# First graph convolution: the shift row added by VectorE instead of GpSimd

## The diff under test

The three additions of the shift row leave GpSimd, which now issues gathers only. VectorE adds the shift to a node tile right before it centres the tile, and to the edges' rows in `X1S`, after the addition of `XSL`. The load of the next `XSL` slab waits for the addition of `XSL` as before; the counts of the semaphore are renumbered.

```diff
         def s_row_at(n, part):
-            return 5 * n + {"scaled": 1, "x1": 2, "sum": 3, "mean": 4, "xc": 5}[part]
+            return 6 * n + {"scaled": 1, "added": 2, "x1": 3, "sum": 4, "mean": 5, "xc": 6}[part]
...
                 def load_src(n, j):
-                    need(sp, s_row, s_row_at(n - 2, "x1"))
+                    need(sp, s_row, s_row_at(n - 2, "added"))
...
                 for h in (1, 0):
                     for k in range(K):
                         gather(E2G[j][:, k, h, :], e2, eidx[:, NG - 2 - 2 * n + h, 1, k:k + 1], c_g[j])
-                for half in range(2):
-                    t, u = tile_at(n, j, half, 0)
-                    pool.wait_ge(s_nl[u], 16 * (t // 8 + 1))
-                    pool.tensor_tensor(X1[u][:, :, :], X1[u][:, :, :], bnrow[:, 1:2, :].to_broadcast([P, R, C]), ALU.add).then_inc(s_n1, 1)
-                pool.wait_ge(s_xsl[n % 2], 16 * (n // 2 + 1))
-                pool.tensor_tensor(XSL[n % 2][:, :, :], XSL[n % 2][:, :, :], bnrow[:, 1:2, :].to_broadcast([P, 2 * K, C]), ALU.add).then_inc(s_xs1, 1)
...
                 dve.wait_ge(s_row, s_row_at(n, "scaled"))
-                dve.wait_ge(s_xs1, n + 1)
+                dve.wait_ge(s_xsl[s], 8 * (n - s) + 16)
                 dve.tensor_tensor(X1S[:, :, :], X1S[:, :, :], XSL[s][:, :, :], ALU.add).then_inc(s_row, 1)
+                dve.wait_ge(s_row, s_row_at(n, "added"))
+                dve.tensor_tensor(X1S[:, :, :], X1S[:, :, :], pair_row(1), ALU.add).then_inc(s_row, 1)
                 dve.wait_ge(s_row, s_row_at(n, "x1"))
...
             def node_centre(t, x):
+                dve.wait_ge(s_nl[x], 2 * (t - x) + 16)
+                dve.tensor_tensor(X1[x][:, :, :], X1[x][:, :, :], pair_row(1), ALU.add).then_inc(s_n1, 1)
                 dve.wait_ge(s_n1, t + 1)
```

## What the kernel has to compute

```python
def reference(x, src, dst, ...):
    edge_index = jnp.stack([src, dst])             # 100000 nodes of 64 channels, 50000 edges
    h = jnp.maximum(_layernorm(x), 0.0)
    x = x + _L0_gnn_ref(h, edge_index, ...)        # two edge convolutions, each with a batch norm behind it
    h = jnp.maximum(_layernorm(x), 0.0)
    x = x + _L1_gnn_ref(h, edge_index, ...)        # two graph convolutions (GCN)
    return x

def _batchnorm(x, gamma, beta):
    return gamma * (x - mean) * jax.lax.rsqrt(var + EPS) + beta      # a scale and a shift per channel

def gcn_conv(x, src, dst, deg_inv_sqrt, W, b):
    h = x @ W
    msg = h[src] * (deg_inv_sqrt[src] * deg_inv_sqrt[dst])[:, None]
    return jax.ops.segment_sum(msg, dst, num_segments=N) + b
```

## Where the time went without the edit

| | |
|---|---|
| median of 2 runs | 3479.54 us (3478.87 to 3480.21) |
| the profiled execution | 3473.94 us, span 3471.9 us |
| VectorE (DVE) busy in the span | 2705.5 us (78%) |
| GpSimd (POOL) busy | 2554.2 us (74%) |
| TensorE (PE) busy | 2204.6 us (63%) |
| ScalarE (ACT) busy | 1299.9 us (37%) |
| the stage from 1660 to 2380 us: DVE, POOL, PE, ACT busy | 642.22, 545.22, 467.10, 380.56 of 720 us |
| the same stretch: granted clock of TensorE | 0.79 |

### Its profile

The page is one execution under the profiler, slowest core; times in us unless marked ns, Lnnn a source line. Parts: engine busy times, 40 slices in busy tenths (PEclk is TensorE's granted clock), DMA queues, the critical chain, the costliest instruction groups (busy, mean ns, idle before and its releaser), DMA issues.

```text
span 3471.9 us, 49266 instructions
## 1 busy us (share of the span) xinstructions
PE 2204.6 (63%) x9074; PEld 1031.4 (30%) x9074; DVE 2705.5 (78%) x6191; ACT 1299.9 (37%) x2406; POOL 2554.2 (74%) x2508
## 2 busy tenths in 40 slices
PE   5981113656665566664666666665778778878776
PEld 1220012222222333332222322222444444444433
DVE  6998778877776777776898888897877777777775
ACT  0003443433332333332455555554433333333333
POOL 4777777777775777776877777774677777777776
PEclk9995555766665666666787777888766665666666
DMA  1116883544443545543555555555322222222221
GB/s 41 26 25 200 294 278 103 138 127 125 125 124 88 81 77 78 81 77 83 114 135 129 131 131 131 128 130 127 65 61 60 62 59 59 60 59 59 57 56 20
DMA packets 359958, 347.58 MB, mean 100 GB/s; under 512 B 163898, under 2 KB 246125, under 8 KB 359880
## 3 DMA queue, kind: packets, MB, share of 16 engines
q1 hardware_dynamic: 284614, 272.64, 25.0%
q0 software_dynamic: 75264, 74.16, 17.6%
q10 hardware_dynamic: 2, 0.00, 0.0%
HBM read 194.66 MB, written 155.75 MB: 101 GB/s over the span
## 4 chain that ended last, share of the span: by engine, by line
POOL 28%; issue 19%; DVE 10%; PE 8%; ACT 2%; DMA 1%; DVEq 1%; ACTq 0%; POOLq 0%; SPq 0%
POOL GF L569 20%; POOL out L643 8%; PE bank L1578 3%; PE bank L1570 2%; DVE HN L1283 2%; DVE xcn L1295 1%; DVE X1S L1225 1%; DVE X1S L1228 1%; ACT sqn L749 1%; ACT HTN L764 1%; DMA GF<-ag,eidx 1%; PE bank L1619 1%; DVE OB L1290 1%; DVE lnn L1275 1%; DVE lns L1241 1%
## 5 line engine op out<-in xcount | busy, mean ns | idle before, releaser
L569 POOL DMA_INDIRECT GF<-e,eidx x784 | 770.4, 983 | 270.6 <-issue 226.8
L643 POOL DMA_INDIRECT out<-XD,sidx x392 | 412.2, 1052 | 130.3 <-issue 116.6
L569 POOL DMA_INDIRECT XD<-in_x,gidx x392 | 389.0, 992 | 159.2 <-issue 126.5
L569 POOL DMA_INDIRECT GF<-ag,eidx x392 | 382.6, 976 | 157.2 <-issue 118.9
L569 POOL DMA_INDIRECT GF<-xx,gidx x392 | 406.1, 1036 | 119.5 <-issue 119.5
L1452 PE MATMUL bank<-ident,HP 128*128 128x128 f32 x196 | 54.6, 434 | 253.7 <-DVE HP L974 253.7
L1436 PE MATMUL bank<-ohc,ohp 128*128 128x392 bf16 x784 | 197.4, 339 | 27.2 <-DVE ohc L915 21.7
L1680 PE MATMUL bank<-ident,ZD 128*65 128x128 f32 x392 | 104.6, 418 | 143.0 <-DVE ZD L1395 143.0
L1688 PE MATMUL bank<-HT,gw 128*64 128x512 f32 x196 | 188.0, 1061 | 0.0
L1690 PE MATMUL bank<-HTD,gw 128*64 128x512 f32 x196 | 187.1, 1057 | 0.0
L625 POOL TENSOR_TENSOR X<-X,bnrow 128x512 f32<-128x512 f32 x98 | 128.3, 1313 | 72.0 <-DMA X<-in_x 71.1
(11 more groups left out here) (264 smaller groups left out, 6161.6 us busy)
## 6 DMA issues: line engine op xcount, KB each, us to landing
xx<-xxt SPq DMA_DIRECT2D x98, 272.0 KB, 4.3
e<-MT SPq DMA_DIRECT2D x196, 128.0 KB, 1.9
xt<-in_x SPq DMA_DIRECT2D x97, 256.0 KB, 4.7
X<-in_x SPq DMA_DIRECT2D x97, 256.0 KB, 4.3
out<-OB SPq DMA_DIRECT2D x97, 256.0 KB, 2.5
hdp<-HDT SPq DMA_DIRECT2D x49, 256.0 KB, 3.1
xs<-GF SPq DMA_DIRECT2D x49, 256.0 KB, 3.1
m1p<-M SPq DMA_DIRECT2D x49, 256.0 KB
```

The costliest lines, as they stand in the source:

```text
L569: pool.indirect_dma_start(out=dest, out_offset=None, in_=table[:, :], in_offset=bass.IndirectOffsetOnAxis(ap=index, axis=0)).then_inc(land ...
L643: pool.indirect_dma_start(out=out[:, :], out_offset=bass.IndirectOffsetOnAxis(ap=sidx[:, NG - 1 - m, k:k + 1], axis=0), in_=XD[:, NG - 1 - ...
```

## Expected

It took a nearly full VectorE and its ring through TensorE and ScalarE as the bound. Added 2.1 and 0.1 us less 1.6 gave 0.6 us a step, partly hidden: likeliest +0.1, some 5 us over 49 steps, 3484 us, range 3452 to 3512.

## Timing with the edit

Slower: a run takes 1.2% more time than it did.

The kernel after takes 3522.16 us (3522.00 to 3522.33, two runs) against 3479.54 us: 42.6 us more, a ratio of 1.0124 with a 95% interval of 1.0094 to 1.0153. The forecast was 3484 us in a range of 3452 to 3512.

What follows compares the result with a forecast made beforehand.

Steps and rivals of the forecast that it cites:

- the stretches: VectorE operations that meet a GpSimd add last until it is over; removing this was to give back 1.6 us a step.
- Taking the additions off GpSimd shortens no wait: VectorE in the stage's step: its idle moments wait for ScalarE's squares, so moving the adds was to shorten no wait.
- nothing on VectorE waits for them: VectorE in the stage's step: none of its operations was said to wait for GpSimd's adds.
- The stretch goes with GpSimd's additions, 1.6 us a step: VectorE's xcn, HN, FLG and factor operations: 0.41 + 0.39 + 0.48 + 0.32 = 1.6 us a step given back.
- The added work costs 2.1 us on VectorE, of which 0.7 us lengthens the ring and the rest hides: Three 0.69 us adds a step; the edges' add lengthens the ring by 0.7 us, node adds precede the square wait.
- 0.1 us for semaphores: Claimed cost on VectorE, per step, of the semaphores of the three added operations: about 0.1 us.
- the two prices of the forecast: Per step: 1.6 us of stretches with the adds on GpSimd, against some 2.1 plus 0.1 us on VectorE.
- the net: Change of the stage's step after added work, returned stretches and hiding: -0.4 to +0.6 us, likeliest +0.1.
- The strongest way to another end that was named: Most stretch on the ring, node adds hidden: a step loses 1.6, gains 0.7 us, about 3435 us; no separate chance.

## Afterwards

### Why the prediction was wrong

**The main cause: TensorE's clock.** The kernel after takes 3522.2 us against 3479.5, and what grew is the number of half steps in which TensorE turns HN at the lower of its two clock levels: 79 of 95 instead of 43 of 96. (A half step is the stretch from one HN, the normalized node tile, to the next; every second one also carries the rows of the edges' sources.) On the ring from HN over the turn, the hidden products, relu, square and row sum to the next HN, the turns then take 1.11 instead of 0.66 us and the pair of products 2.08 instead of 1.13. A step at the lower level costs about 17.1 us, in either kernel. That the clock can decide was shown by work that does nothing: with all additions of the shift left out on both engines the kernel took 3497 us, more than the kernel before, at a granted clock of 0.65 in the stage; with ten unneeded turns a step put into that same kernel the clock was 0.91 and the time 3391 us, 106 us less.

**How much of the loss it is.** With the same ten turns the kernel before took 3484.4 us and the kernel after 3501.5 us, both at a clock of 0.85 in the stage. So some 17 us of the 42.6 remain at an equal clock; they are what the additions cost net of the stretches. By this comparison the other 22 to 26 us go with the clock (without turns the kernel before took 3482.8 us beside these runs, 39.4 less than the kernel after). Two runs were expected to show more and did not: the turns left the kernel before where it was, though its clock rose from 0.78 to 0.85, and with four turns more in the other half step the kernel after took 3519.0 us at a clock of 0.82, as those turns stood ahead of real work.

**Why the clock fell.** The removal alone is enough for a lower clock. With the additions off GpSimd and none put on VectorE, VectorE is no longer stretched and frees TensorE's PSUM sooner; in two steps of equal length TensorE began its second products 13.84 us after the first HN instead of 14.60 us, and then idled longer for the next HN. Ahead of the turn that follows the edges' rows, the median idle of all 49 steps was 1.93 us in the kernel before, 2.94 us with no additions and 3.22 us in the kernel after, where the edges' addition sits in just that gap. That this idle is what brings the clock down is argued and not shown: it doesn't sort the steps of one kernel. In the kernel before the median was 1.97 us ahead of the 35 turns at the upper level and 0.96 us ahead of the 14 at the lower one. The Trainium skill, TensorE: Matmul & The Clock Gate, section "HAM oscillation — how this bites in real kernels", tells of a matmul kernel in which waits for a DMA between groups of products bring the clock down, so that each next group starts slowly. The traces agree from kernel to kernel (the clock in the stage was 0.78, 0.65 and 0.75 at the three medians above), though not in step: the longest idle doesn't have the lowest clock.

**The sum, term by term.** From the half steps' mean durations and shares of the kernel before, the one without additions, and the kernel after:

```
term                                                       us a step
stretches gone, at the shares of before
  0.714*(5.87-6.07) + 0.286*(7.09-7.07)
  + 0.383*(8.12-9.26) + 0.617*(9.84-10.05)                    -0.70
more half steps at the lower clock (before to no additions)
  (0.851-0.286)*(7.09-5.87) + (0.854-0.617)*(9.84-8.12)       +1.10
three additions on VectorE, at the shares of after
  0.286*(6.60-5.87) + 0.714*(7.09-7.09)
  + 0.043*(9.80-8.12) + 0.957*(10.05-9.84)                    +0.48
sum                                                           +0.88   measured 16.98 - 16.10 = 0.88
```

The forecast had no second line. Without it, in this order, the step would have become 0.22 us shorter, some 11 us in all. The change of the shares from no additions to after is worth another 0.01 us. The split depends on the order in which the terms are taken and on sorting half steps by one turn: with the stretches at the shares of the kernel without additions, the first line is -0.36 and the second +0.75. The experiments above carry the cause without it.

**"Taking the additions off GpSimd shortens no wait" and "nothing on VectorE waits for them": right.** But it is not the whole of what they did. They also delayed VectorE, and through it placed TensorE's work closer to the next HN. Without them the clock in the stage was 0.65 instead of 0.78.

**"The stretch goes with GpSimd's additions, 1.6 us a step": right in the operations, too large in the step.** xcn went from 896 to 692 ns, HN from 887 to 692, FLG from 642 to 135 and the factor from 486 to 168. The Trainium skill, SBUF — State Buffer, section "Who interferes with whom", says that a VectorE operation with two SBUF inputs and a GpSimd operation that reads SBUF exclude each other, the second to issue waiting for the first. The trace agrees that they exclude each other: an xcn that met an addition of 1.27 us took 2.12 us, where it takes 0.69 us alone. It doesn't show the order, as the record of that xcn begins 0.29 us ahead of the addition's. In the step the relief was 0.36 to 0.70 us by the sums above: in half steps at the lower clock the stretches made a difference of -0.02 and 0.21 us, in those at the upper clock 0.20 and 1.14 us.

**"The added work costs 2.1 us on VectorE, of which 0.7 us lengthens the ring and the rest hides": right in kind, somewhat too large.** It cost 0.48 us a step, as nearly every half step ran at the lower clock, where TensorE and ScalarE's part of the ring covers the additions: the half step without the edges' rows is 7.09 us with and without them. At the upper clock it cost 0.73 us in that half step alone (6.60 against 5.87). The forecast's 0.1 us for semaphores was too small: each xcn stood idle for 0.25 us until the addition ahead of it had written its tile, 0.5 us a step.

With the clock held up the two prices of the forecast come near: with ten turns in each, the kernel without additions took 3391 us, with the additions on GpSimd 3484 and with them on VectorE 3501.5, so they cost 1.9 and 2.3 us a step, where the forecast had 1.6 and 2.2. (The first ran beside a kernel before that was 7 us faster, and at a clock of 0.91 against 0.85.) The net between them, 17 us or 0.35 us a step, lies in the forecast's range.

**The step that failed** is the net: it took TensorE's part of the ring as a fixed length, although the profile before already showed it in two lengths, 0.66 and 1.11 us for the same turns, with a granted clock of 0.79 in the stage. In its place the runs showed two lengths whose shares moved: the half steps at the lower clock went from 43 of 96 to 79 of 95, and the step grew by 0.88 us where +0.1 was forecast. The strongest way to another end that was named, a faster one of 3435 us, had the same gap. A range up to 3512 us left no room for a stage that goes from under half to over four fifths low-clock half steps.

What stays open: which of the two kinds of addition on VectorE, nodes' or edges', contributes more was not measured. Putting the edges' addition where VectorE waits gave runs from 3467 to 3522 us that went with the clock, so it says nothing on the position. What in TensorE's work sets the level from one step to the next is open too.

### What to carry to other kernels

Where TensorE is on a ring with idle gaps (here of 2 to 3 us) and the profile shows one operation in two lengths, a change on another engine can tip its clock, and that term (here 0.75 to 1.1 us a step) can be larger than the net of the work moved; list both lengths and their shares before summing. Taking work away can lengthen the gaps and lose time, so try beside it a few unneeded turns in the gap, and look whether they delay what stands behind them: the same ten turns gained 106 us in the kernel without additions, 21 us in the kernel after and nothing in the kernel before. Of an operation that is stretched by another engine, count only what the step loses by it, not the sum of the stretches.

### What the runs showed of the hardware that was not expected

- A kernel that leaves out the three additions of each step took 3497.1 us against 3482.8 us for the one that has them, at a stage clock of 0.65 against 0.78.
- Ten unneeded 128x128 turns a step raised that clock to 0.91 and cut the step of that kernel from 16.53 to 14.41 us.
- One kernel ran within a single trace at 16.16 us a step with a clock of 0.81 and, from about 1960 us on, at 17.07 us with 0.70, with no difference in its instructions.
